# A recommendation tower on one core: another order of lookups, products and layers on TensorE

### What is the reference?

```python
combined = jnp.concatenate([dense_features[:, None, :], sparse_features], axis=1)
interactions = jnp.einsum('bnd,bmd->bnm', combined, combined)
z = jnp.concatenate([dense_features, interactions[:, _TRIU_I, _TRIU_J]], axis=1)
h = jnp.concatenate([z, r_dense_features], axis=1)
h = jnp.maximum(h @ W_top1 + b_top1, 0.0)      # 607 -> 512
h = jnp.maximum(h @ W_top2 + b_top2, 0.0)      # 512 -> 256
y = h @ W_top3                                 # 256 -> 1
```

### What was edited?

The even subtiles take seven lookups and the odd ones three, where both took five. All six sums of a unit's first two layers stand beside the odd subtile; the third layer comes in the next even subtile, after a lookup and six pieces of products. Products stand in runs of three, three and two pieces instead of four runs of two. In the last two subtiles the layers of unit 6 move ahead, among the last gathered rows. The ids for the lookups are loaded in parts of 3 and 7 tables instead of 5 and 5, the first alone, ahead of the first table.

```diff
-PARTS = ((0, 5), (5, NHOT))
-FIRST_IDS = 2
-EVEN = "t L5 g0 g1 L6 g2 g3 L7 g4 g5 L8 g6 g7 T0 D L9 T1 H4 H5 W T2 H6".split()
-ODD = "t L0 g0 g1 L1 g2 g3 L2 g4 g5 L3 g6 g7 T0 H0 T1 L4 H1 T2 H2 H3".split()
-FIRST = "S0 S1 S2 L0 T0 S3 L1 S4 L2 T1 S5 L3 S6 T2 L4 S7 T3 L5 S8 D L6 S9 T4".split()
-SECOND = "L0 g0 g1 L1 g2 g3 L2 g4 g5 L3 g6 g7 T0 T1 L4 T2".split()
-THIRD = "t x L5 g0 g1 L6 g2 g3 L7 g4 g5 L8 g6 g7 T0 D L9 T1 T2 M".split()
-LAST = "t g0 g1 T0 g2 g3 T1 g4 g5 T2 g6 g7".split()
-AFTER = "t H0 g0 g1 g2 g3 H1 g4 g5 g6 g7 H2 H3 H4 H5 W X0 X1 X2 X3 H6 X4 X5 X6".split()
+PARTS = ((0, 3), (3, NHOT))
+FIRST_IDS = 1
+EVEN = "t L3 g0 g1 g2 L4 g3 g4 g5 H6 L5 g6 g7 L6 T0 L7 T1 D L8 T2 L9".split()
+ODD = "t L0 g0 g1 g2 L1 g3 g4 g5 L2 g6 g7 T0 H0 H1 T1 H2 H3 H4 T2 H5 W".split()
+FIRST = "S0 S1 L0 S2 L1 T0 S3 L2 S4 L3 T1 S5 L4 S6 T2 L5 S7 L6 T3 S8 D S9".split()
+SECOND = "L0 y L1 g0 g1 g2 L2 g3 g4 g5 T0 L3 g6 g7 T1 L4 T2".split()
+THIRD = "t x L5 g0 g1 g2 L6 g3 g4 g5 L7 g6 g7 T0 D L8 T1 L9 T2 M".split()
+LAST = "t g0 g1 g2 g3 H0 g4 g5 g6 g7 H1 T0 H2 H3 T1 H4 H5 W T2 H6".split()
+AFTER = "t X0 g0 g1 g2 g3 X1 g4 g5 g6 g7 X2 X3 X4 X5 X6".split()
...
             sp.dma_start(all_ids[:, 0:1, :], ids[:, 0:1, :]).then_inc(first_ids_loaded, 16)
-            load_table(sp, 0)
             sp.dma_start(hot_ids[:, 0:FIRST_IDS, :].rearrange("p t s -> p (t s)"),
                          ids_by_unit[0:1, 0:FIRST_IDS * UNIT].to_broadcast([P, FIRST_IDS * UNIT])
                          ).then_inc(first_hot_ids_loaded, 16)
+            load_table(sp, 0)
+            load_hot_ids(0, 0)
             load_table(sp, 2)
-            load_hot_ids(0, 0)
+            load_hot_ids(0, 1)
             load_table(sp, 4)
             sp.dma_start(all_ids[:, 1:NS, :], ids[:, 1:NS, :]).then_inc(ids_loaded, 16)
             load_table(sp, 5)
-            load_hot_ids(0, 1)
             load_table(sp, 6)
```

More of the change, by code:

```diff
@@ L84, in in_order @@
         layers = nu - 2 if step in (LAST, AFTER) else u - 1 if j % 2 else u - 2
-        of = {"t": ("T", j - 1), "x": ("T", j - 1), "M": ("M", 0), "g": ("G", j - 1), "T": ("T", j), "D": ("D", u), "S": ("S", 0),
+        of = {"t": ("T", j - 1), "x": ("T", j - 1), "y": ("T", j - 1), "M": ("M", 0), "g": ("G", j - 1), "T": ("T", j), "D": ("D", u), "S": ("S", 0),
               "L": ("L", u + j % 2), "H": ("H", layers), "W": ("W", layers), "X": ("H", nu - 1)}
@@ L88, in in_order @@
             kind, at = of[x[0]]
-            out.append((kind, at, NB - 1 if x == "t" else NB if x == "x" else int(x[1:] or 0)))
+            out.append((kind, at, NB - 1 if x == "t" else NB if x in "xy" else int(x[1:] or 0)))
     return out
```

### What does the profiler show before the change?

One profiled execution on the slowest core, in us unless ns is written; L12 is line 12 of the kernel. 1 busy time (PEld: TensorE's weight loads), 2 busy tenths in 40 slices (PEclk: granted clock), 3 DMA queues, 4 the chain that ended last, 5 costly groups with the idle time before them and its releaser, 6 DMA issues.

```text
span 380.3 us, 13326 instructions
## 1 busy us (share of the span) xinstructions
PE 336.8 (89%) x6058; PEld 308.0 (81%) x6058; DVE 208.1 (55%) x197; ACT 177.8 (47%) x251; POOL 264.0 (69%) x281
## 2 busy tenths in 40 slices
PE   0675998969999999989999999989999899976897
PEld 0664977958998899978898899978999899965796
DVE  2995993835476663846475663846466563500000
ACT  3463653543546354552545454462545455365132
POOL 6888877777777777777777777777777777740330
PEclk9996998989999999999999999999999999999999
DMA  7999182356225362256225362256325342252210
GB/s 208 255 268 293 44 302 62 101 161 184 85 69 189 92 192 71 87 179 198 69 71 188 93 198 66 69 194 176 99 64 195 83 132 71 63 183 96 74 36 3
DMA packets 30791, 50.05 MB, mean 132 GB/s; under 512 B 18387, under 2 KB 20463, under 8 KB 30736
## 3 DMA queue, kind: packets, MB, share of 16 engines
q1 hardware_dynamic: 21372, 30.16, 25.2%
q0 software_dynamic: 8768, 17.37, 17.4%
q10 hardware_dynamic: 596, 1.68, 1.5%
HBM read 38.68 MB, written 10.49 MB: 129 GB/s over the span
## 4 chain that ended last, share of the span: by engine, by line
PE 74%; POOL 15%; issue 6%; DVE 1%; ACT 1%; DMA 1%
PE sums L370 17%; POOL rows L322 15%; PE sums L372 15%; PE quads L389 12%; PE sums L409 10%; PE sums L420 7%; PE turned L358 6%; PE sums L400 4%; PE sums L435 1%; ACT h L600 1%; DVE weighed L536 1%; DMA rows<-table,all_ids 1%; DVE weighed L533 1%; PE sums L482 1%; DMA all_ids<-ids 0%
## 5 line engine op out<-in xcount | busy, mean ns | idle before, releaser
L322 POOL DMA_INDIRECT rows<-table,all_ids x262 | 256.1, 978 | 80.8 <-issue 78.0
L525 DVE TENSOR_TENSOR onehot<-hot_ids,numbers 125x1024 fp32r<-125x1024 int32 x154 | 181.3, 1218 | 108.3 <-PE sums L372 85.2
L370 PE MATMUL sums<-onehot,hot_hi 125*128 125x256 f32 x616 | 162.9, 301 | 13.9 <-DVE hot_lo L509 13.8
L372 PE MATMUL sums<-onehot,hot_lo 125*128 125x256 f32 x616 | 155.1, 288 | 0.1
L370 PEld LDWEIGHTS sums<-onehot,hot_hi 125*128 125x128 f32 x616 | 120.8, 196 | 15.9 <-issue 12.4
L372 PEld LDWEIGHTS sums<-onehot,hot_lo 125*128 125x128 f32 x616 | 120.7, 196 | 0.3 <-issue 0.3
L583 ACT ACTIVATE feats<-sums 128x256 f32<-128x256 f32 x77 | 53.1, 690 | 101.2 <-PE sums L372 94.1
L566 ACT ACTIVATE feats<-turned 128x512 f32<-128x512 f32 (+1 forms) x66 | 79.1, 1206 | 25.5 <-PE turned L358 25.5
L389 PE MATMUL quads<-feats 128*27 128x27 f32 x4096 | 56.4, 192 | 5.7 <-issue 3.4
L389 PEld LDWEIGHTS quads<-feats 128*27 128x27 f32 x4096 | 45.7, 104 | 18.8 <-issue 6.1
L358 PE MATMUL turned<-ident,rows 128*128 128x128 f32 x262 | 41.5, 282 | 14.2 <-DMA rows<-table,all_ids 12.5
(11 more groups left out here) (44 smaller groups left out, 81.6 us busy)
## 6 DMA issues: line engine op xcount, KB each, us to landing
hot_ids<-ids_by_unit SPq DMA_DIRECT2D x15, 640.0 KB, 5.7
gram_scratch<-gram SPq DMA_DIRECT2D x7, 864.0 KB, 3.7
rows<-table,all_ids POOLq DMA_INDIRECT x262, 4.8
gram_scratch<-gram SPq DMA_DIRECT2D x7, 416.0 KB, 4.5
z<-gram_scratch SPq DMA_DIRECT2D x84, 29.2 KB
feats<-table SPq DMA_DIRECT2D x4, 448.0 KB
w<-table SPq DMA_DIRECT2D x3, 448.0 KB
dense_t<-dense_by_dim SPq DMA_DIRECT2D x8, 128.0 KB, 2.4
```

Source lines behind the costliest of these rows:

```text
L322: nc.gpsimd.indirect_dma_start(out=rows[:, j % 2, f, :], out_offset=None, in_=tables[t], in_offset=bass.IndirectOffsetOnAxis(ap=all_ids[:, ...
L370: nc.tensor.matmul(sums[:, n % SB, 0:UNIT], hot_hi[0:TP, t, chunk, :], pick, start=(chunk == 0), stop=False)
L372: last = nc.tensor.matmul(sums[:, n % SB, 0:UNIT], hot_lo[0:TP, t, chunk, :], pick, start=False, stop=(chunk == NCH - 1))
L525: nc.vector.tensor_tensor(onehot[0:TP, (2 * m + c2) % OB, :, :], hot_ids[0:TP, t, :].unsqueeze(1).to_broadcast([TP, HC, UNIT]), numbers[0: ...
```

### What were the times without the change?

| | before |
|---|---|
| time, median of 3 runs | 382.11 us (381.33 to 384.54) |
| time of the profiled execution | 382.19 us |
| its span | 380.3 us |
| TensorE busy | 336.8 us (89%) |
| GpSimd busy | 264.0 us (69%) |
| VectorE busy | 208.1 us (55%) |
| ScalarE busy | 177.8 us (47%) |
| share of the chain that ended last | PE 74%, POOL 15%, issue 6% |

### Faster or slower?

Slower: a run takes 0.81% more time than it did.

The changed kernel takes 385.85 us (median of 11 runs, 382.94 to 388.21) against 382.11 us before (11 runs beside them). The ratio is 1.0081, with a 95% interval from 1.0047 to 1.0114: 0.8% or some 3 us slower (the medians differ by 3.7). The profiled execution took 384.98 us, its span is 383.1 us.

The account below looks back on a forecast made before the run. TensorE was taken as the limit from about 80 us. Removed waits (6.9 us) and longer product runs (1 us) gave some 8 us, of which about 4 remain after the tail: 382.1 - 4 = 378.0 us, range 373.5 to 383.0.

Parts of the forecast that it names:

- TensorE is the limit from 80 us on, and the earlier table preparation gives almost nothing: From about 80 us TensorE, busy 41.8 of each unit's 43.2 us, limits; earlier table preparation gives almost nothing.
- The third layer's wait of 6.9 us goes: Before the tail, TensorE's six waits for the weighed sum, 6.9 us in all, vanish, covered by a lookup.
- Products in runs of three pieces instead of two give 1 us: In each subtile, products are entered and left three times, not four; estimated some 2 us, counted as 1 us.
- its 0.2 us for each run saved: In the products of a subtile, the estimated cost of each entering and leaving: 0.2 us, some 2 us in all.
- TensorE reaches the last gathers' subtile some 8 us earlier: At the end of the body, the removed waits and longer product runs bring TensorE there some 8 us earlier.
- About 4 of these 8 us are lost again in the tail: In the tail, unit 6's layers wait about 5 us for z, products queued behind; of 8 us about 4 remain.
- The way to the other side: Beside one subtile, six sums get z 1.5 us late in six units, plus the tail's loss: 387 us; slower 0.11.

### Why was the prediction wrong?

The main cause of the slowdown is the new order of the last two subtiles, in which the layers of unit 6 (the last unit but one) stand ahead of the last products. It costs 7.6 us: with only the order of those two subtiles put back, the changed kernel took 378.27 us instead of 385.85. The same new order alone in the kernel before made it 391.64 us instead of 383.14. In all six traces the end, from the transpose that opens the next-to-last subtile's step to the last activation, takes 37.7 to 39.1 us in the old order and 46.3 to 46.7 in the new one. TensorE meets the first layer of unit 6 before its z (the products, which go through memory into another order) has come back (the last load is issued at 341.0 us and lands at 343.2), and stands 4.23 us. It then works 5.8 us at half the clock, and the last products' copy comes at 366.97 us instead of 358.13. The last round trip through memory begins 8.8 us later, with too little left to cover it, and 2.0 us of waits for the last z follow. Without this end the rest of the change is a gain of about 1.2% (interval 0.4 to 1.9).

Point by point:

- *TensorE is the limit from 80 us on, and the earlier table preparation gives almost nothing.* Right as far as the trace shows: the transpose that opens the fifth subtile's step begins at 104.16 us before and at 103.86 after. The opening of the fourth, at 80 us, waited for gathers before and waits for them still, 2.1 us. One reading was off: the 4.6 us wait for gathers lies at 33 us, the one at 80 us was 3.6.
- *The third layer's wait of 6.9 us goes.* Right: none of the six is left in the body, where two lookups and six pieces of products now stand between weighing and third layer. One of 1.1 us is new at the end, where the third layer of unit 6 again stands right behind its weighing.
- *Products in runs of three pieces instead of two give 1 us.* Not borne out; no row stood behind its 0.2 us for each run saved. From 100 to 326 us the products, with the change to what follows them, took 3.39 us a subtile before (35.6 us for 42 runs, four a subtile) and 3.86 after (42.5 us for 33 runs, three a subtile), which is 5.2 us over 11 subtiles. Pairs instead of threes in the changed order, with the old end and a few other entries moved, brought 378.27 down to 373.17 us. But threes alone in the order before changed nothing that can be told (382.3 against 383.14 us). So a cost shows only in the new order, and what it is there stays open.
- *TensorE reaches the last gathers' subtile some 8 us earlier.* This term was too large: it was 4.75 us in the trace (334.71 against 339.46), and with the old order at the end the time fell by 4.9 us. The wait was gained, and the products took longer.
- *About 4 of these 8 us are lost again in the tail.* This is the step that turned the gain into a loss. The mechanism was named, a stand of about 5 us for z with products queued behind it, and it measured 4.23 us, for 16.2 us from store to landing against 12.0 us of work in between. What the new order costs was mis-sized: 7.5 us in the trace (an end of 46.34 us against 38.85), not 4. By the prediction's own terms the end up to the last products' copy grows by 10 to 12 us and the rest shrinks by 6 to 8; it grew by 13.6 and shrank by 6.1. A term for the clock was missing: 5.8 us at 0.50 instead of 1.00, worth at most 2.9 us. How much of that was lost time is not shown, for with the old end one kernel ran its end at a mean clock of 0.91 in 39.12 us and another at 1.00 in 37.81.
- *The two together.* With 4.75 us gained and 7.5 lost, 2.7 are left over on the slow side, and the spans differ by 2.8. Either error alone would have left the kernel slightly faster than before, at 381 to 382 us.
- *The way to the other side was a z that comes late beside every odd subtile.* It did not happen: between 100 and 326 us TensorE shows no wait for z.

"TensorE: Matmul & The Clock Gate" of the Trainium skill (Part 1, the HAM clock gate) says that an idle array falls to 1.2 GHz. The trace of the changed kernel agrees: the granted clock goes from 1.00 to 0.50 of the full 2.4 GHz during the stand.

### What carries over to other kernels?

Before work is moved ahead of a point where an in-order engine used to wait, add up the round trip that feeds it, from the producer's last instruction to the consumer's first: here some 16 us, against about 12 us of work in between. A wait on TensorE is priced with the work queued behind it and with what that work in turn holds up: here a stand of 4.23 us came with an end 7.5 us longer. A change of several parts is worth taking apart: without its new end and with products in pairs, this one was a gain of 2.8%.

### What did the runs show of the hardware that was not expected?

- The half clock (0.50 granted) came near the end with either order. In the changed kernel it came during the stand for z and lasted beyond 349 us. In the kernel before, given the new end, it was there at 343 us, ahead of the stand of 3.91 us, after TensorE had been busy 1.65 us of the four from 338 to 342. In the kernel before itself TensorE was busy 1.72 us of the same four, and the clock stayed at 1.00. With the old end the mean from 330 to 345 us was 1.00 in one kernel and 0.77 in another. What decides it is not shown.
- Small matmuls in a long run have no fixed price. 128 records of the products took 1.21 us at 362.27 and 2.29 us at 364.56 in the changed kernel (each up to the next instruction), the latter with a gap of 0.89 us in which the trace shows no releaser. "Runtime: NRT & Kernel Launch" of the Trainium skill (Instruction fetch mechanics) says that instructions are fetched in 16 KiB blocks over a DMA queue; the page of the profile agrees on the size (48 packets, 0.79 MB), but no run here shows that this makes the gaps.
- Loading z back is mostly issuing: in the changed kernel 12 transfers of 29 KB took SyncE's queue 9.8 us, about 0.77 us each and a little between them, of 16.2 us from store to landing.
